# Expert tiles: up weights fetched from DRAM for each tile, the norm's scale moved to the rows

**Profile.** One profiled execution on the slowest core, in us unless ns is written; L12 is line 12 of the kernel. 1 busy time (PEld: TensorE's weight loads), 2 busy tenths in 40 slices (PEclk: granted clock), 3 DMA queues, 4 the chain that ended last, 5 costly groups with the idle time before them and its releaser, 6 DMA issues.

```text
span 1841.7 us, 43030 instructions
## 1 busy us (share of the span) xinstructions
PE 1595.2 (87%) x10623; PEld 1332.2 (72%) x10624; DVE 1280.5 (70%) x3679; ACT 1149.7 (62%) x3802; POOL 952.5 (52%) x1774
## 2 busy tenths in 40 slices
PE   4999999999999959999999997699999973019887
PEld 2999999999999946777767776477777752018776
DVE  6788888888888766777677777478888857005443
ACT  0666666666666655777777773099999970005554
POOL 2455555555555523555555550156776750756555
PEclk8999999999999978999999999799999995559999
DMA  8700001000000100000000000000000002113330
GB/s 223 91 0 0 0 0 46 0 0 0 0 0 5 29 1 1 1 1 0 0 0 0 0 1 1 1 7 18 11 11 17 12 19 93 48 28 51 50 44 17
DMA packets 53988, 37.90 MB, mean 21 GB/s; under 512 B 10642, under 2 KB 49712, under 8 KB 53704
## 3 DMA queue, kind: packets, MB, share of 16 engines
q1 hardware_dynamic: 41656, 30.99, 7.3%
q0 software_dynamic: 12272, 6.22, 2.5%
HBM read 22.00 MB, written 17.86 MB: 22 GB/s over the span
## 4 chain that ended last, share of the span: by engine, by line
PE 63%; DVE 11%; issue 9%; DVEq 6%; ACT 5%; POOL 3%; POOLq 3%; DMA 1%; SPq 1%; ACTq 0%
PE bank L285 19%; PE bank L1794 6%; PE bank L1614 6%; PE bank L1590 6%; PE bank L1582 6%; PE bank L1814 3%; PE bank L1622 3%; ACT bank L1453 3%; DVE parts L1163 3%; POOL sorted_x L714 2%; PE bank L1806 2%; DVEq L1349 2%; PE bank L1800 1%; POOLq L315 1%; DVE bank L1195 1%
## 5 line engine op out<-in xcount | busy, mean ns | idle before, releaser
L285 PE MATMUL bank<-parts 128*128 128x512 f32 x2304 | 599.5, 406 | 18.2 <-DVE parts L1163 4.1
L285 PEld LDWEIGHTS bank<-parts 128*128 128x128 f32 x2304 | 417.7, 190 | 145.0 <-DVE parts L1163 61.4
L628 POOL TENSOR_TENSOR parts<-arena,parts 128x512 fp32r<-128x512 f32 x128 | 164.5, 1285 | 196.7 <-ACT parts L1446 196.7
L1387 ACT ACTIVATE arena<-bank,small 128x128 f32<-128x128 f32 x512 | 179.9, 377 | 82.7 <-DVE small L1074 82.7
L1453 ACT ACTIVATE bank<-bank,vecT 128x512 f32<-128x512 f32 x256 | 169.5, 662 | 97.3 <-PE bank L285 96.0
L1496 ACT ACTIVATE arena<-bank,small 128x128 f32<-128x128 f32 x512 | 179.5, 386 | 1.0 <-DVE small L1293 1.0
L726 POOL DMA_INDIRECT out<-arena x71 | 109.5, 1542 | 82.0 <-DVE arena L1365 78.8
L1394 ACT ACTIVATE arena<-bank 128x512 f32<-128x512 f32 x128 | 76.5, 597 | 111.6 <-PE bank L285 106.8
L1195 DVE TENSOR_TENSOR bank<-bank,arena 128x512 f32<-128x512 f32 x128 | 89.3, 697 | 81.2 <-ACT bank L1453 81.2
L1549 ACT ACTIVATE arena<-bank,arena 128x128 f32<-128x128 f32 x284 | 81.1, 368 | 83.9 <-PE bank L1851 83.9
L1794 PE MATMUL bank<-arena 64*128 64x256 f32 x512 | 129.1, 407 | 1.1 <-ACT arena L1496 1.0
(11 more groups left out here) (368 smaller groups left out, 3567.9 us busy)
## 6 DMA issues: line engine op xcount, KB each, us to landing
sorted_x<-empty SPq DMA_DIRECT2D x1, 4579.5 KB, 47.4
arena<-sorted_x SPq DMA_DIRECT2D x71, 64.5 KB, 1.8
out<-big SPq DMA_DIRECT2D x16, 256.0 KB, 2.3
wide<-ids_rows SPq DMA_DIRECT2D x3, 896.0 KB, 11.2
big<-in_L_ffn_w SPq DMA_DIRECT2D x1, 2048.0 KB, 9.5
con<-in_constants SPq DMA_DIRECT2D x1, 1681.5 KB, 7.0
out<-arena POOLq DMA_INDIRECT x71
sorted_x<-wide,arena POOLq DMA_INDIRECT x64, 2.3
```

The source lines that it names most:

```text
L285: last = eng.matmul(dst, lhs[a], rhs[b], start=start and k == 0, stop=stop and k == 2)
L628: pool.tensor_tensor(hid_lo[:, c % 4], hid[:, (c // 2) % 2], hid_hi[:, c % 4].bitcast(F32), ALU.subtract).then_inc(lo_even, 1)
L1387: last = act.activation(prob[:, c, :], C[h][:, k * P:k * P + P], ACT.Exp, bias=negm[:, c:c + 1], scale=SCALE, accum_out=rsum[:, c:c + 1])
```

**Old kernel.**

- time, median of 3 runs: 1844.79 us (1844.62 to 1846.36)
- time of the profiled execution: 1843.51 us
- its span: 1841.7 us
- busy share of the span: TensorE, VectorE, ScalarE, GpSimd: 87%, 70%, 62%, 52%
- mean busy share of the 16 DMA engines, 1692.5 to 1713.4 us: 0.36
- routing and scatter of rows: about 1519 to 1646 us
- expert tiles: about 1646 us to the end

**Computes.**

```python
def _moe(xf, router_w, router_b, w1, b1, w2, b2):
    T = xf.shape[0]
    probs = jax.nn.softmax(xf @ router_w + router_b, axis=-1)
    _, topk_idx = jax.lax.top_k(probs, TOP_K)
    capacity = int(np.ceil(T * CAPACITY_FACTOR / N_EXPERTS))
    out = jnp.zeros_like(xf)
    tok = jnp.arange(T)
    for i in range(N_EXPERTS):
        mask = (topk_idx == i).any(-1)
        pos = jnp.where(mask, tok, T)
        sel = jnp.sort(pos)[:capacity]
        xi = xf[jnp.minimum(sel, T - 1)]
        hi = jax.nn.gelu(xi @ w1[i] + b1[i], approximate=False)
        yi = hi @ w2[i] + b2[i]
        out = out.at[sel].set(yi, mode='drop')
    return out

...
h2 = _layernorm(x, ln2_g, ln2_b)          # normed * ln2_g + ln2_b
moe_out = _moe(h2.reshape(-1, D), router_w, router_b, w1, b1, w2, b2)
return x + moe_out.reshape(B, S, D)
```

**Patch.** The up weights of a tile come from DRAM by a transfer that SyncE issues, three tiles ahead, at an address from a register that SyncE loads from `table_i`; each of the four buffers has a semaphore (`f_win`), for which TensorE waits in place of `f_w`. They are not scaled by the second norm's scale; ScalarE applies that when it copies the turned rows. VectorE still copies the two biases of each tile, and ScalarE waits for them ahead of GELU. The scaling of the resident `w1` is gone, and the resident `w1` is still loaded, for the matmuls that fold the norm's shift into the bias.

```diff
+        f_win = [sem(f"f_win{k}") for k in range(4)]
...
             sp.wait_ge(scattered, 16 * nb)
+            sp.wait_ge(e_dve, 5)
...
                     sp.dma_start(tile_x[:, n, :], sorted_x[at((t + 3) * P, P), :]).then_inc(f_in[n], 16)
+                    e = sp.value_load(table_i[0:1, at(t + 3)], min_val=0, max_val=MOE_E - 1)
+                    wait(sp, f_u, t)
+                    sp.dma_start(tile_w1[:, n, :], io["L1_ffn_w1"][at(e), :, :].rearrange("o d f -> d (o f)")).then_inc(f_win[n], 16)
...
-            dve.wait_ge(e_act, 2)
-
...
                     wait(dve, f_g, t - 2)
-                    dve.tensor_copy(tile_w1[:, m, :].unsqueeze(1), w1[:, at(e), :])
                     dve.tensor_copy(tile_b1[:, m, :], b1[:, at(e * MOE_C, MOE_C)])
                     dve.tensor_copy(tile_b2[:, m, :].unsqueeze(1), b2[:, at(e), :])
                     dve.drain().then_inc(f_w, 1)
...
-            act.wait_ge(e_pe, 3)
-            for e in range(MOE_E):
-                act.activation(w1[:, e, :], w1[:, e, :], ACT.Copy, scale=g2_col)
-            act.drain().then_inc(e_act, 1)
...
-                    act.activation(tile_xT[:, (k + 1) % 2, :], A[(k + 1) % 2][:, 0:P], ACT.Copy).then_inc(f_xt, 1)
+                    act.activation(tile_xT[:, (k + 1) % 2, :], A[(k + 1) % 2][:, 0:P], ACT.Copy, scale=g2_col).then_inc(f_xt, 1)
                 if ontile(t):
                     wait(act, f_d, t - 1)
+                    wait(act, f_w, t + 1)
                     wait(act, f_u, t + 1)
...
                     wait(pe, f_g, t - 1)
-                    wait(pe, f_w, t + 1)
+                    wait(pe, f_win[k], 16 * i + 16)
                     wait(pe, f_xt, t + 1)
```

**Forecast.** The prediction took VectorE's work per tile as the bound, before and after: 1844.8 us, less 20 us over 58 tiles, plus 2 us for the first tile's weights, gives 1827 us, range 1816 to 1843.

**Effect.** Run time stayed within half a per cent, down by 0.49%.

The changed kernel takes 1836.45 us (median of 4 runs, 1835.75 to 1836.71) against 1845.13 us before (4 runs, 1844.62 to 1846.36). The ratio is 0.9951, 95% interval 0.9934 to 0.9969: 8.7 us faster, where 18 were forecast.

What follows compares the result with a forecast made beforehand.

Steps and rivals of the forecast that it cites:

- VectorE's turn: Expert tiles: VectorE's work per tile, said to set the pace at 2.62 us, falling to about 2.20 us.
- a tile would then take 2.25 to 2.3 us: Expert tiles: new time per tile after the weight copy leaves VectorE; 0.35 us less over 58 tiles, 20 us.
- the weights' transfers might crowd out the output writes: Expert tiles: weights delay result writes whose four buffers VectorE awaits; 2.9 us a tile, end about 1862 us; slower 0.14.
- SyncE's issue as the other way to a slower tile: Expert tiles: SyncE's issue becomes the slowest turn; 2.9 us a tile, end about 1862 us; slower 0.14.
- The DMA engines' load of 2.0 us a tile: Expert tiles: 1.07 us for weights plus 0.94 us for today's traffic, just under the new pace.
- the first tile would lose 2 us waiting for its weights: Start of the expert tiles: first tile waits for weights behind SyncE's register load, about 2 us added.
- GELU, which now waits for the bias copies, needs no term of its own: Expert tiles: ScalarE's wait named only as why the bias copies stay in VectorE's work; no time given.

Runs made afterwards that it cites:

- both moves: Changed kernel with VectorE's token copy one tile later and its bias copies one tile earlier: 1817.35 us, ratio 0.9844 to the kernel before.

**Why the prediction was right in its direction and wrong in its size.**

**That VectorE's turn set the pace before, and that taking the weight copy out would make the tiles faster: right.** Before, TensorE idled 18.4 us ahead of its up matmuls, 17.7 us of it for VectorE; after, 0.4 us in all. VectorE's busy time in a 21 us stretch fell from 10.34 to 7.52 us, and the kernel took 1836.45 us in place of 1845.13.

**That a tile would then take 2.25 to 2.3 us, 0.35 us less over 58 tiles, so 20 us: this is the step that failed.** The tile took 2.43 us, 0.19 us less than the 2.62 us of before; over 58 tiles that is 11 us. The prediction took the slowest engine's own turn as the new pace and counted the loop between the engines only as a danger. The main cause of the small gain is that loop: each output write of GpSimd must have landed before VectorE may copy the token numbers of the tile four further on, and everything else that VectorE does for the coming tiles stands behind that copy in its order. Four tiles then take the landing (4.26 us) plus 5.46 us of work around the ring, 9.72 us. VectorE's own turn was sized about right, at 2.20 us: where the landing did not hold it, two of its sums started 2.08 us apart. What failed is that this turn was taken for the pace. With the token copy alone moved one tile later, so that each landing has one more tile of time, the kernel took 1816.88 us, 29.0 us less than before, and a tile took 2.15 us, with TensorE busy 41.77 of 41.90 us. That is more than the whole gain forecast, with the weights still coming from DRAM. So about 20 us of what the change had to give were kept back by that one wait.

**That the weights' transfers might crowd out the output writes: it happened, more mildly than priced.** The prediction gave it as the way to a slower kernel, with 2.9 us a tile. The chain shows 2.43 us. With the same transfers cut to an eighth of their bytes (the later tiles then multiply by partly stale weights, with the same work and waits), the writes landed in 3.2 us in place of 4.1 us, four tiles took 8.70 us in place of 9.72 us, and the kernel took 1820.78 us. The bytes account for about 16 of the 20 us kept back; even at the short landing the ring still stood at 2.18 us, just over TensorE's pace. Before the change the ring did no harm: the token copy waited 0.9 us for the output in the whole tile stage, since VectorE's 2.62 us a tile were slower than it (with the one landing that this trace shows, 3.18 us, and the same 5.46 us of work the ring would take 2.16 us a tile, an estimate). The same rival had SyncE's issue as the other way to a slower tile; that did not come: TensorE's up matmuls, which wait for the weights, stood 0.4 us in the whole stage, 0.3 us of it for ScalarE.

The Trainium skill bears on the lengthened landing. "DMA: Bandwidth & Descriptors", section "SWDGE vs HWDGE vs iDMA", says that GpSimd's software-made and SyncE's hardware-made descriptors enter different queues inside the same DMA engines, and that an engine takes turns between them. The traces show that both kinds landed later beside the full weights, the row transfers of SyncE in 2.2 us against 1.8 us before, the output writes of GpSimd in 4.1 us against 3.2 us with an eighth of the bytes. That fits with shared engines; whether taking turns is what costs the time, no run here shows.

**The DMA engines' load of 2.0 us a tile: right enough.** It was worked out as 0.94 us a tile for the traffic of before plus 1.07 us for the weights. Measured is 0.81 of the time in one 21 us stretch and 0.78 in a stretch twice as long, at 2.43 us a tile 1.97 and 1.90 us. The estimate was of throughput, and throughput didn't bind: with the token copy moved the same bytes came at 2.15 us a tile. What bound was the landing time at that load.

**That the first tile would lose 2 us waiting for its weights: wrong, but the 2 us came from elsewhere.** TensorE's up matmuls never stood for weights. These rows are GpSimd's writes in the timelines (start us, us, what, idle before): the last one of the scatter, then the first and the eighth output write, before:

```profile
1644.01 0.97 POOL L714 DMA_INDIRECT sorted_x<-wide,arena  x1 [0.30 <-issue]
1657.68 1.58 POOL L726 DMA_INDIRECT out<-arena  x1 [12.70 <-DVE arena L1365]
...
1673.01 1.54 POOL L726 DMA_INDIRECT out<-arena  x1 [1.00 <-DVE arena L1365]
```

and after:

```profile
1646.24 0.97 POOL L719 DMA_INDIRECT sorted_x<-wide,arena  x1 [0.30 <-issue]
1660.40 1.58 POOL L731 DMA_INDIRECT out<-arena  x1 [13.19 <-DVE arena L1367]
...
1677.29 1.54 POOL L731 DMA_INDIRECT out<-arena  x1 [2.13 <-DVE arena L1367]
```

Counted from the last write of the scatter, the first output write is at 13.67 us before and 14.16 us after, 0.5 us later; the eighth at 29.00 and 31.05 us, 2.05 us later. Before, the first tiles ran at TensorE's pace of about 2.03 us while VectorE used up its lead. After, the ring binds almost from the start and that quick stretch is lost. The sum closes: the 63 writes behind the eighth took 161.9 us before (the last starts at 1834.92) and 150.8 us after (at 1828.06), 11.1 us less, and with the 2.05 us taken off that is the 9.0 us of the stage within 0.1 us.

**That GELU, which now waits for the bias copies, needs no term of its own: right, though the profile invites the opposite.** The prediction named that wait only as the reason why VectorE's turn still counts. It is the largest new wait, 51.7 us. Copying the biases a tile earlier cut it to 0.7 us, and the kernel took 1834.15 us, with an interval that overlaps the changed kernel's.

**What to carry to other kernels.**

When an engine's work is cut, the next limit may be no engine at all but a ring of buffers: its period is the transfer's landing plus the work from the landing to the next issue, divided by the number of buffers. Work that sum out for every ring before forecasting, and with a landing for the traffic that the change adds, not for today's. In an in-order loop, ask of each wait for a buffer whether it stands ahead of work that others need: placing it one tile later here gave about 20 us on top of the change, as much as the change itself was hoped to give, with no more buffers. More output buffers in place of the move were not tried. The Trainium skill, "Perfetto Trace Analysis", section "Optimization Strategy", reads a gap that repeats steadily on the engine that should be saturated as a possible shortage of buffers; the runs here agree that a ring of buffers was at fault, but the cure was when the slot was asked for, and the largest repeated wait (GELU's) was only its follower.

**What the runs showed of the hardware.**

The landing time of the indirect output writes (128 rows of 512 bytes, added into DRAM) grew with the load before the DMA engines were full. With the engines' share at 0.48 (1692.5 to 1734.4 us, an eighth of the bytes) a write landed in 3.2 us, at 0.78 in 4.1 us, at 0.85, with the token copy moved, in 4.2 us, and at 0.88, with both moves, in 4.4 us (the landings are medians of all 71 writes). GpSimd's own time to issue a write didn't change: 1.54 us in all of them.
